# Attention over image tokens in one launch: GpSimd's subtraction waits for the rounding, no longer for the sum

**Profiler page.** One profiled execution on the slowest core, in us unless ns is written; L12 is line 12 of the kernel. 1 busy time (PEld: TensorE's weight loads), 2 busy tenths in 40 slices (PEclk: granted clock), 3 DMA queues, 4 the chain that ended last, 5 costly groups with the idle time before them and its releaser, 6 DMA issues.

```text
span 3963.6 us, 45100 instructions
## 1 busy us (share of the span) xinstructions
PE 3671.9 (93%) x15968; PEld 2883.2 (73%) x15968; DVE 2871.7 (72%) x2719; ACT 2253.1 (57%) x2434; POOL 2511.7 (63%) x1361
## 2 busy tenths in 40 slices
PE   7888889999999999999999999999989999999998
PEld 5666667777777777777777777777777777777776
DVE  6777777777777777767777777776777777777772
ACT  4555565556565566555655556655565656655552
POOL 2555666666666666666666666666666766666662
PEclk9989999999999999999999999999999999999998
DMA  2222233233332333232332333223332233322343
GB/s 97 84 75 84 88 111 104 93 124 119 108 101 93 124 119 107 99 122 100 123 103 100 127 105 122 94 102 117 110 119 99 94 120 115 120 91 84 120 144 112
DMA packets 184575, 423.25 MB, mean 107 GB/s; under 512 B 21920, under 2 KB 32800, under 8 KB 184352
## 3 DMA queue, kind: packets, MB, share of 16 engines
q1 hardware_dynamic: 184352, 420.37, 31.0%
HBM read 326.18 MB, written 93.72 MB: 106 GB/s over the span
## 4 chain that ended last, share of the span: by engine, by line
PE 59%; DVE 19%; issue 6%; ACT 6%; POOL 5%; DMA 3%; SPq 1%; POOLq 0%; ACTq 0%; DVEq 0%
PE ps_c L888 18%; PE ps_m L918 9%; DVE sums L824 9%; PE ps_o L948 6%; PE ps_o L951 6%; PE ps_s L997 6%; PE ps_s L995 6%; DVE nmx L750 4%; PE ps_c L906 4%; POOL pl L563 3%; ACT work L664 3%; PE ps_m L1030 2%; DMA xs<-x_dram 2%; DVE work L830 1%; ACT work L674 1%
## 5 line engine op out<-in xcount | busy, mean ns | idle before, releaser
L563 POOL TENSOR_TENSOR pl<-work,ph 128x1024 fp32r<-128x1024 f32 x768 | 1877.3, 2444 | 1284.4 <-DVE sums L824 1036.7
L664 ACT ACTIVATE work<-ps_s 128x1024 f32<-128x1024 f32 x768 | 789.2, 1028 | 1201.9 <-PE ps_s L997 1187.4
L750 DVE TENSOR_REDUCE nmx<-ps_m 128x1 f32<-128x1024 f32 x764 | 932.1, 1220 | 399.7 <-PE ps_m L918 399.6
L824 DVE TENSOR_TENSOR sums<-sums,work 128x1024 f32<-128x1024 f32 x576 | 970.4, 1685 | 111.1 <-ACT work L664 108.1
L667 ACT ACTIVATE ph<-work 128x1024 fp32r<-128x1024 f32 x768 | 815.1, 1061 | 24.3
L918 PE MATMUL ps_m<-ka,qa 128*128 128x512 f32 x1528 | 517.8, 420 | 178.0 <-DVE nmx L750 99.0
L995 PE MATMUL ps_s<-qa,ka 128*128 128x512 f32 x1536 | 519.1, 420 | 19.4 <-DMA qb<-max_row 18.6
L948 PE MATMUL ps_o<-ph,v 128*128 128x512 f32 x1536 | 493.4, 403 | 31.5 <-DVE v L735 29.2
L918 PEld LDWEIGHTS ps_m<-ka,qa 128*128 128x128 f32 x1528 | 264.3, 192 | 339.0 <-DVE nmx L750 184.3
L951 PE MATMUL ps_o<-pl,v 128*128 128x512 f32 x1536 | 485.9, 398 | 9.8 <-POOL pl L563 9.8
L997 PE MATMUL ps_s<-qb,kb 65*128 65x512 f32 x1536 | 493.6, 403 | 0.0
(11 more groups left out here) (149 smaller groups left out, 4671.8 us busy)
## 6 DMA issues: line engine op xcount, KB each, us to landing
w_h<-wo_hi_scratch SPq DMA_DIRECT2D x86, 384.0 KB, 4.2
w_l<-wo_lo_scratch SPq DMA_DIRECT2D x86, 384.0 KB, 5.3
wqk_h<-w_hi_scratch SPq DMA_DIRECT2D x84, 384.0 KB, 4.1
wqk_l<-w_lo_scratch SPq DMA_DIRECT2D x84, 384.0 KB, 4.6
work<-inv_scratch SPq DMA_DIRECT2D x96, 256.0 KB, 3.6
o_scratch<-oh SPq DMA_DIRECT2D x94, 256.0 KB, 2.0
o_scratch<-ol SPq DMA_DIRECT2D x94, 256.0 KB, 2.3
work<-x_dram SPq DMA_DIRECT2D x90, 256.0 KB, 4.7
```

What stands on the lines that cost most here:

```text
L563: nc.gpsimd.tensor_tensor(pl[:, s % 2, :], p_f[:, s % 2, :], ph[:, s % PH, :].bitcast(F32), ALU.subtract).then_inc(p_lo, 1)
L664: nc.scalar.activation(p_f[:, s % 2, :], ps_s[:], ACT.Exp).then_inc(p_exp, 1)
L750: nc.vector.tensor_reduce(nmx[:, hd % 2, m:m + 1], bank[:], AX_X, ALU.max, negate=True).then_inc(max_done, 1)
L824: nc.vector.tensor_tensor(sums[:], p_f[:, (s - 1) % 2, :] if t == 1 else sums[:], p_f[:, s % 2, :], ALU.add).then_inc(p_sum, 1)
```

**Starting point.**

| what | value |
|---|---|
| median of 3 runs | 3963.32 us (3962.68 to 3964.44) |
| profiled execution: its time / its span | 3965.36 us / 3963.6 us |
| granted TensorE clock, mean | 0.979 |
| TensorE busy (matmul) | 3671.9 us, 93% |
| VectorE busy | 2871.7 us, 72% |
| GpSimd busy | 2511.7 us, 63% |
| ScalarE busy | 2253.1 us, 57% |
| L563 GpSimd, pl | 768 of 2444 ns |
| L667 ScalarE, ph | 768 of 1061 ns |
| L750 VectorE, maximum | 764 of 1220 ns |
| L824 VectorE, sums of sums and p | 576 of 1685 ns |
| TensorE idle before L918 | 178.0 us, of them 99.0 for VectorE's maxima |
| TensorE idle before L951 | 9.8 us, for GpSimd's pl |
| chain that ended last, by engine | PE 59%, DVE 19%, issue 6%, ACT 6%, POOL 5% |

**Computes.**

```python
qkv = xs @ in_proj_w.T + in_proj_b          # xs: normalised x, 8 x 1024 x 768
scores = einsum('bhqd,bhkd->bhqk', q, k) / sqrt(64)
attn = softmax(scores, axis=-1)
out = einsum('bhqk,bhkd->bhqd', attn, v)    # 12 heads of 64
out = out @ out_proj_w.T + out_proj_b
return x + out                              # back in channels-first layout
```

**Patch.** One wait of GpSimd's before the subtraction is removed. The others stay: on ScalarE's rounding (`p_hi`) and on the matmuls that last read this buffer of `pl` (`pv`).

```diff
                 pool.wait_ge(p_hi, s + 1)
-                pool.wait_ge(p_sum, added(s))
                 wait(pool, pv, s - 1)
                 nc.gpsimd.tensor_tensor(pl[:, s % 2, :], p_f[:, s % 2, :], ph[:, s % PH, :].bitcast(F32), ALU.subtract).then_inc(p_lo, 1)
```

**Estimate beforehand.** The prediction took TensorE, busy for 93% of the span, to set the pace. To 3963 us it added 66 us for collisions and took off 40 us of relief, giving 3989 us, range 3925 to 4050 us.

**Effect.** Change in run time: +6.6%.

The changed kernel takes 4227.46 us (4220.95 to 4231.55, 4 runs) against 3963.88 us (3962.68 to 3966.33, 4 runs) for the kernel before: a ratio of 1.0663, 95% interval 1.0644 to 1.0681. It is slower by 264 us, 6.6%; the forecast was 3989 us.

A forecast was written before the change was run, and what follows sets the result against it.

The forecast's parts named there:

- earlier low parts: TensorE's low-part matmuls (L951) idled only 9.8 us for GpSimd, so hardly any of GpSimd's 1036.7 us wait is on TensorE's path.
- two SBUF operations that exclude each other: VectorE's addition at 2033.29, begun during GpSimd's multiplication, took 2.54 us instead of 1.22, ending 1.08 us after the multiplication.
- when the subtraction starts: In the two-maxima step, GpSimd's subtraction would follow the high part's end at 2026.81, running from about 2026.9 to 2029.3.
- the whole term: Next maximum and its matmul 0.35 us later in two two-maxima steps of each of 95 heads: 66 us lost.
- The small collisions: In two-maxima steps the addition, meeting an earlier subtraction, would end near 2030.4 instead of 2029.64, delaying the next maximum 0.35 us.
- The relief: GpSimd's earlier multiplication lets the addition at 2033.29 end some 0.6 us sooner; 40 of TensorE's 99 us maxima waits come back.

**Why the prediction was wrong.**

**The main cause.** In step 2 of each head (the third of its eight) GpSimd's subtraction now starts 0.19 us (median) ahead of VectorE's addition, in 89 of 96 heads. The two exclude each other, the addition takes 3.14 us in the mean instead of 1.23, and TensorE stands still for 1.87 us in the mean in front of the second maximum matmul of step 3, against 0.04 before. The removal in that step alone, with the wait kept in the other seven, makes the kernel 193 us slower (3963 to 4156 us); and with the addition put ahead of the maximum in that step, all waits as in the changed kernel, 210 of the 264 us are gone (4017.56 us).

**Right: TensorE doesn't gain from earlier low parts.** The forecast said that GpSimd's 1036.7 us of waiting for the addition lie hardly at all on TensorE's path. TensorE's idle time for `pl` went from 9.8 to 8.3 us.

**Right: two SBUF operations that exclude each other.** The forecast read it off one addition of 2.54 us that began during a multiplication of GpSimd's. In the changed kernel's trace 391 of 672 additions to the sums start while a long GpSimd operation (over 2 us) runs, and their ends lie 1.08 us behind that operation's end in the median (1.08 to 1.09 us from the 5th to the 95th percentile); the others take 1.22 us in the median. In the same trace 417 maxima, which read PSUM, start while one runs and take 1.20 to 1.23 us each, and 89 additions that read PSUM and SBUF do so at 1.22 to 1.23 us. The Trainium skill, "SBUF — State Buffer", section "Who interferes with whom", states just this: a VectorE instruction with two SBUF inputs contends with a GpSimd instruction that reads SBUF, the first to start holds the port for its whole instruction and the other blocks fully. By that rule, the trace agrees: with a subtraction of 0.74 us in place of 2.4 the addition took 1.61 us.

**The step that failed: when the subtraction starts.** The forecast let it start at the end of the rounding, as it does in a step with two maxima, and took two collisions of 0.35 us for TensorE in each head: 95 x 2 x 0.35 = 66 us. It passed over the other wait that stands beside the removed one, on the low-part matmuls of two steps before. In step 2 those come late, since TensorE's program has the projection chain ahead of them there and behind them in the other steps, and they release the subtraction 1.6 us after the rounding, just ahead of the addition. The hold is then nearly the full 2.4 us. This was there to be read: in the trace before, those matmuls end near 2023.7 and the addition starts at 2024.11. Measured, this one collision costs about 200 us (193 with the wait removed there alone, 210 back with the addition put first), three times the whole term.

**The small collisions: the sum about right, in part by luck.** With the big one avoided by the order of VectorE's work, the addition of step 3 takes 1.98 us and ends 0.76 us later after its exponential than before (forecast: the same 0.76 us), and 54 us of loss stay in all (forecast: 66, less a relief of 40). But they are not two equal parts of 0.35 us a head: in that run the step behind this addition, step 4, is 0.83 us longer, and step 5 is 0.38 us shorter.

**The relief didn't come.** The forecast wanted 40 of TensorE's 99 us of waiting for maxima back, because the multiplication of step 4 would be over before that step's addition. It put that at 0.6 us sooner and 40 us in all without working either out (2.54 less 1.22 would be 1.32 us). In the changed kernel that addition does get shorter (1.45 us against 2.40), but its end lies 5.37 us after its exponential's against 5.40 before, since VectorE is late by then: the addition of step 3 ends 7.48 us after its exponential's end, against 3.94. The waits for maxima grew to 286.8 us.

**A second price, not forecast: TensorE's clock.** Of the 260 us between the two spans 65 are longer busy time of TensorE for the same matmuls. Some 50 of them are the clock, by an estimate: TensorE was busy for 250 us at the lower level (1.2 GHz) against 148 before, and projection matmuls start 0.43 us apart there against 0.23. The mean granted clock is 0.967 against 0.979; behind one stall of 1.85 us the granted clock is 0.57 over the next 4 us.

**A repair at the place of the race moves it.** The wait put back in step 2 alone gives 4098 us, not the 3985 that was expected of it: the late subtraction is followed by the next one without a gap, which then beats the addition of step 3. With the wait in steps 2 and 3 it is 3998 us, in steps 2 to 5 it is 3955 us, against 3964 us for the kernel before. So leaving it out in steps 0, 1, 6 and 7 costs nothing. But it brings no new collisions there: the additions that start during a long GpSimd operation are 90, 92 and 84 of 96 in steps 4, 6 and 7 of that run, against 90, 92 and 94 in the kernel before. Whether a new one in those steps would cost time was not tested.

**What to carry to other kernels.**

Before a wait between two engines is taken away, look at whether it keeps two operations apart that exclude each other, and who waits behind each: here the wait let the operation that TensorE hung on (VectorE's addition, then the maximum) go first, at the expense of one that had slack. Work out the new start from every wait that is left, step by step over the whole period of the schedule, not from the one that is usually last; here a start 0.2 us ahead of the rival's cost nearly the full length of the hold. Where such a wait is wanted gone, take it out only where nothing critical stands behind the loser, or put the loser's work first in its own engine's order.

**What the runs showed of the hardware.**

- A subtraction that starts 0.19 us ahead holds back an addition of two SBUF tiles until it is over; the addition then needs only 1.08 us more, against 1.22 us undisturbed. Its recorded time includes the hold (3.14 us in the mean).
- An addition that is being held goes ahead of GpSimd's next operation: with the wait back in step 2 alone, the multiplication right behind a subtraction took 3.14 us instead of 2.40, from 2086.60 to 2089.74, while the held addition finished at 2087.51. Over the changed kernel's trace the 309 subtractions that start during an addition take 2.65 us in the mean, the others 2.40. The reverse hold is thus short.
- Behind one TensorE stall of 1.85 us the granted clock was 0.57 over 4 us, behind another of 1.86 us it stayed at 1.00.
